# Probability-value products of a graph attention layer: four key blocks per run instead of two

## The chip, the cores and the metric

The kernel runs on one core of a Trainium2 chip. The metric is the device time of one execution in microseconds (us); lower is better. Times are compared as medians of several runs.

## What is computed

For each of 8 graphs of 1024 nodes with 512 features: a layer norm and a ReLU, 16-head attention whose scores get twice the dense `adj` matrix as bias, an output projection, and the residual. Rows of scores that are all zero would give zero, which the kernel handles with a factor on the row sum.

```python
h = jnp.maximum(_layernorm(x), 0.0)
q, k, v = (split_heads(h @ W.T) for W in (Wq, Wk, Wv))
a = einsum('bhnd,bhmd->bhnm', q, k) * 512 ** -0.5 + (adj + adj)[:, None]
p = softmax(a, axis=-1)
o = einsum('bhnm,bhmd->bhnd', p, v)
return x + merge_heads(o) @ Wo.T
```

## The kernel before, in words

Heads are taken in four groups of four (G = 4, J = 4 heads, `HD` = 32), queries in eight tiles of 128 rows (T = 8), keys in eight blocks of 128. Every engine has its own program, written out by hand, in the same order of "ticks": a batch has 256, a group 64, a query tile 8. Waits are on semaphores. The middle six batches are one loop; the first and the last are written out apart.

In an even tick TensorE makes one head's scores of a tile against all 1024 keys: two 512-column matrix multiplies into one of two score buffers (line 530). VectorE then adds the bias and takes the row's extreme (line 810, called the maximum below), and in the next odd tick ScalarE makes the exponentials into `probs` (line 650). Scores wait until the exponentials of the scores two before are done.

Ten ticks behind (`T_LAG`), in every tick, TensorE transposes one key block of the four heads' probabilities (line 495) into one of two buffers `blockT`, and a copy brings it to `probsT`: VectorE for blocks 1, 3 and 7 of a tile (line 819), ScalarE for the others (line 619). The transposes of a block wait for the copy of the block two before it, because they overwrite its buffer (lines 488 to 493). VectorE's program has the maximum of an even tick ahead of the copy of the odd tick after it, and work that retires a finished side unit at the end of a tick.

Twelve ticks behind (`PV_LAG`), in every odd tick, TensorE multiplies two key blocks with the values (`products`, line 505): per block four multiplies, one for each head, each in a 32-column strip of the array, two passes per multiply in the trace; they add up in `o_acc`. `probsT` is a ring of four blocks; a copy waits until the products of the block four before it are done.

Between these, `plan` (lines 48 to 76) puts "side" work of other steps into ticks, one unit at a time through one PSUM bank `side`: projections `k`, `q`, `vT` of the next group (four parts, three 512-column multiplies each, line 465), the transposes `v` (line 469) and, for the next batch's x tiles, `hT` (line 448), the row-sum factors `rT` and `rB` (lines 473, 476), and the output projection `o` of the batch before (line 481). `four(s)` puts four parts into ticks s to s + 3, `two(s)` two each into s and s + 1. In a tick TensorE's order is scores, transposes, side part, products. A side unit is retired by VectorE (`k` and `q`: low half, line 701, behind ScalarE's high half, lines 597 and 608; `hT` line 706; `rB` line 717; `o` line 721) or by ScalarE (`vT`, `v`), and the next unit's first part waits for that.

Of the kernel before, what the change touches and what calls it, by code (L numbers as in the profile page):

```python
# [8 lines left out]
ACT = mybir.ActivationFunctionType  # L9

P = 128
# [3 lines left out]
J = P // HD  # L15
# [19 lines left out]
PV_LAG = 12  # L35
# [93 lines left out]
def adj_gnn(nc, x, adj, wq, wk, wv, wo, ident_in, pick_in, out):  # L129
    with ExitStack() as ctx:  # L130
        def sb(name, shape, dt=F32):
            return ctx.enter_context(nc.sbuf_tensor(name, shape, dt))

        def psum(name, shape):
            return ctx.enter_context(nc.psum_tensor(name, shape, F32))

        def sem(name):
            return ctx.enter_context(nc.semaphore(name))
# [18 lines left out]
        v_sb = sb("v_sb", [P, 2, T, P])  # L157
        adj_sb = sb("adj_sb", [P, T, N])
        probs = sb("probs", [P, 2, J, N])
        probsT = sb("probsT", [P, 4, J * P])  # L160
        neg_max = sb("neg_max", [P, 2, T * J])
        row_sum = sb("row_sum", [P, 2, T * J])
        keep = sb("keep", [P, 16])
# [6 lines left out]
        blockT = psum("blockT", [P, 2, J * P])  # L170
# [49 lines left out]
        act_brought = sem("act_brought")  # L220
        dve_brought = sem("dve_brought")
        pv_done = sem("pv_done")
# [7 lines left out]
        def wait(eng, s, value):  # L230

            if not isinstance(value, int) or value > 0:
                eng.wait_ge(s, value)
# [42 lines left out]
        def brought(eng, i_tile, mi):  # L276

            if mi in DVE_BLOCKS:
                wait(eng, dve_brought, i_tile * len(DVE_BLOCKS) + DVE_BLOCKS.index(mi) + 1)
            else:  # L280
                acts = [m for m in range(8) if m not in DVE_BLOCKS]
                wait(eng, act_brought, i_tile * len(acts) + acts.index(mi) + 1)
# [155 lines left out]
        def _(pe):  # L438
# [60 lines left out]
            def products(tile, half_index, gi, t, mi):  # L499

                brought(pe, tile, mi)
                if mi == 0 and t % 4 == 0:
                    wait(pe, o_brought, half_index)
                for j in range(J):
                    last = nc.tensor.matmul(o_acc[j * HD:(j + 1) * HD, (t % 4) * P:(t % 4 + 1) * P],  # L505
                                            v_sb[:, gi % 2, mi, j * HD:(j + 1) * HD],
                                            probsT[:, mi % 4, j * P:(j + 1) * P],
                                            start=mi == 0, stop=mi == 7, tile_position=(0, j * HD))
                last.then_inc(pv_done, 1)

# [6 lines left out]
            def body(b, first, last):  # L517
                for tick in range(BSLOTS + (TAIL if last else 0)):
                    g, t, mi = tick // SLOTS, tick % SLOTS // 8, tick % 8
                    if tick < BSLOTS and mi % 2 == 0:  # L520
                        j = mi // 2
                        s = tick // 2
                        if t == 0:
                            for c in range(2):
                                wait(pe, k_stacked[c][j], (b * G + g + 1) * 16 * 4)
                        if t % 4 == 0:
                            wait(pe, q_stacked[t // 4][j], (b * G + g + 1) * 16 * 4)
                        wait(pe, exp_done, b * STEPS + s - 1)
                        for c in range(2):
                            mm = nc.tensor.matmul(scores[:, s % 2, c * D:(c + 1) * D],  # L530
                                                  q_stack[:, j, t * P:(t + 1) * P],
                                                  k_stack[:, g % 2, j, c * D:(c + 1) * D], start=True, stop=True)
                        mm.then_inc(qk_done, 1)
                    i = tick - T_LAG
                    if not (first and i < 0) and i < BSLOTS:
                        transposes(b * G * T + i // 8, i // 8 % T, i % 8)
                    for s, gu, u, p, end in PLAN:
                        if s != tick or not exists(gu, u, first, last):
                            continue
                        if u[0] == "hT":  # L540
                            bb, gg = b + 1, 0
                        elif u[0] in ("k", "q", "vT", "v"):
                            bb, gg = fed(b, gu, u)
                        elif u in (("rT", 1), ("rB", 1)):
                            bb, gg = b, gu - 1
                        else:
                            bb, gg = b, gu
                        side_part(bb, gg, u, p, end, unit_index(b, first, last, gu, u))
                    if tick % 2 == PV_LAG % 2:
                        continue  # L550
                    for i in (tick - PV_LAG - 1, tick - PV_LAG):
                        if not (first and i < 0) and i < BSLOTS:
                            products(b * G * T + i // 8, b * G * 2 + i // 32, i // SLOTS % G, i // 8 % T, i % 8)

# [14 lines left out]
        def _(act):  # L569
# [45 lines left out]
            def bring(tile, mi):  # L615

                act.wait_ge(block_done, tile * 8 + mi + 1)
                wait(act, pv_done, tile * 8 + mi - 3)
                nc.scalar.activation(probsT[:, mi % 4, :], blockT[:, mi % 2, :], ACT.Copy).then_inc(act_brought, 1)  # L619

            def bring_o(half_index, pv_count, o_used):

# [46 lines left out]
        def _(dve):  # L669
# [130 lines left out]
            def body(b, first, last):  # L800
                for tick in range(BSLOTS + (TAIL if last else 0)):
                    g, t, mi = tick // SLOTS, tick % SLOTS // 8, tick % 8
                    group_tick = tick % SLOTS
                    if tick < BSLOTS and mi % 2 == 0:
                        j, s = mi // 2, tick // 2
                        wait_apart(dve, qk_done, b * STEPS + s + 1)
                        if g == 0 and j == 0:
                            wait_apart(dve, adj_loaded[t], (b + 1) * 16)

                        nc.vector.tensor_tensor_reduce(  # L810
                            out=scores[:, s % 2, :], in0=scores[:, s % 2, :], in1=adj_sb[:, t, :], scale=-2.0,
                            scalar=BIG, op0=ALU.add, op1=ALU.min,
                            accum_out=neg_max[:, g % 2, t * J + j:t * J + j + 1]).then_inc(max_done, 1)
                    i = tick - T_LAG
                    if i % 8 in DVE_BLOCKS and not (first and i < 0) and i < BSLOTS:
                        tile, m = b * G * T + i // 8, i % 8
                        dve.wait_ge(block_done, tile * 8 + m + 1)
                        wait(dve, pv_done, tile * 8 + m - 3)
                        nc.vector.tensor_copy(probsT[:, m % 4, :], blockT[:, m % 2, :]).then_inc(dve_brought, 1)  # L819

                    for s, gu, u, _, _ in PLAN:
                        step = tick - (s - INVERT_STEPS - 1)
                        if u[0] == "rT" and 0 <= step < INVERT_STEPS and exists(gu, u, first, last):
                            gg = gu - 1 if u[1] == 1 else gu
                            invert(b, gg, u[1], rt_last(b, first, last, gu, u), step)
                    step = tick - (BSLOTS + 7)
                    if last and 0 <= step < INVERT_STEPS:
                        invert(b, G - 1, 1, unit_index(b, first, last, G - 1, ("rT", 0)) + 1, step)
                    if not last:
                        for t2, slots in enumerate(NORM_AT):  # L830
                            for step, s in zip((norm_stats, norm_moments, normalise), slots):
                                if s == tick:
                                    step(b + 1, t2)
                    for gu, u in units_ending(tick, first, last):
                        bb, gg = (b, gu)
                        if u[0] in ("k", "q", "vT", "v"):
                            bb, gg = fed(b, gu, u)
                        elif u[0] == "hT":
                            bb = b + 1
                        elif u[0] == "rB" and u[1] == 1:  # L840
                            bb, gg = (b, gu - 1) if gu > 0 else (b - 1, G - 1)
                        elif u[0] == "o":
                            bb = b - 1
                        retire(bb, gg, u, unit_index(b, first, last, gu, u),
                               split_index(b, gu, u) if u[0] in SPLIT else 0)
# [54 lines left out]
```

## Time and profile before

| what | value |
|---|---|
| median of three runs | 3134.8 us (3132.86 to 3136.98) |
| the profiled execution: its span | 3137.0 us |
| TensorE (PE) busy | 98% of the span |
| VectorE (DVE) busy | 67% |
| ScalarE (ACT) busy | 68% |

The span of the profiled execution is the only time that it has in the record; the median of the unprofiled runs is 2.2 us under it. Matrix multiplies are pipelined, and the ends in their rows are modelled, so the busy time of TensorE says little by itself: start-to-start times of its instructions are the sounder measure. PE in a row is the multiply, PEld the load of its stationary operand. In a timeline row, "x8" merges eight instructions in a row, and the number behind the start is their length from the first start to the last end. Where a stretch cuts a group, its row counts the instructions inside the stretch only.

### The profile page before, as it was taken

To read this page: it belongs to the slowest core of one execution; us is meant where nothing else is said; L and a number is where in the kernel's file an instruction comes from. 1 tells how busy PE (TensorE), PEld (TensorE's weight loads), DVE (VectorE), ACT (ScalarE), POOL (GpSimd) and SP (SyncE) were. 2 spreads that over 40 slices of the span, in tenths; PEclk is the share of its full clock that TensorE was granted. 3 is DMA by queue.
4 is the path that set the end of the run, shared out by engine and by line. 5 is a ranking of instruction groups with operands and counts; after the bars stand their busy time and mean duration, and the time that the engine had idled before them with its cause. 6 is when DMAs were issued, how large, how long until landed. Compare 5 with 4: busy or idle time off the path is not lost.

```text
span 3137.0 us, 83137 instructions
## 1 busy us (share of the span) xinstructions
PE 3063.6 (98%) x30272; PEld 2230.7 (71%) x30272; DVE 2093.9 (67%) x3781; ACT 2122.6 (68%) x3716; POOL 51.4 (2%) x132
## 2 busy tenths in 40 slices
PE   6999999999999999999999999999989999999999
PEld 4777767777677776777667776677766777767775
DVE  5667756677467774677656776567765677756675
ACT  4777756777467774677647776577765677757784
POOL 0000000000000000000000000000000000000000
PEclk8999999999999999999999999999999999999999
DMA  7322432224322243222432234322343223432221
GB/s 240 114 74 75 114 113 80 74 68 125 96 80 70 70 134 88 80 66 74 137 85 80 65 81 130 89 75 67 89 118 94 70 70 90 124 87 64 63 62 41
DMA packets 235499, 283.41 MB, mean 90 GB/s; under 512 B 38544, under 2 KB 133904, under 8 KB 234288
## 3 DMA queue, kind: packets, MB, share of 16 engines
q1 hardware_dynamic: 235056, 277.63, 31.9%
q8 instruction: 262, 4.29, 0.6%
q14 instruction: 181, 1.48, 0.2%
HBM read 120.19 MB, written 23.07 MB: 46 GB/s over the span
## 4 chain that ended last, share of the span: by engine, by line
PE 91%; issue 3%; SPq 2%; DVE 2%; DMA 1%; ACT 1%; DVEq 0%; ACTq 0%; POOL 0%; POOLq 0%
PE blockT L495 27%; PE scores L530 20%; PE o_acc L505 17%; PE side L465 16%; PE side L481 6%; SPq L332 2%; PE side L476 1%; PE scores L481 1%; PE side L469 1%; DVE probsT L819 1%; DMA xbuf<-in_x 1%; PE side L448 1%; ACT part_hi L597 0%; PE scores L465 0%; SPq L322 0%
## 5 line engine op out<-in xcount | busy, mean ns | idle before, releaser
L810 DVE CUSTOM_DVE_ANT_0 scores<-scores,adj_sb 128x1024 f32<-128x1024 f32 x1024 | 1260.6, 1231 | 743.8 <-PE scores L530 740.8
L650 ACT ACTIVATE probs<-scores,neg_max 128x1024 f32<-128x1024 f32 x1024 | 1141.7, 1115 | 270.8 <-DVE neg_max L810 220.1
L495 PE MATMUL blockT<-ident,probs 128*128 128x128 f32 x8192 | 1159.8, 274 | 8.0 <-DVE probsT L819 4.2
L619 ACT ACTIVATE probsT<-blockT 128x512 f32<-128x512 f32 x1280 | 753.9, 597 | 607.6 <-PE blockT L495 602.6
L495 PEld LDWEIGHTS blockT<-ident,probs 128*128 128x128 f32 x8192 | 985.9, 141 | 235.6 <-issue 32.2
L530 PE MATMUL scores<-k_stack,q_stack 128*128 128x512 f32 x2048 | 752.6, 449 | 34.7 <-issue 28.4
L505 PE MATMUL o_acc<-probsT,v_sb 128*32 128x128 f32 x16384 | 660.1, 279 | 0.4 <-ACT oT L625 0.4
L465 PE MATMUL side<-hT_hi,w_part 128*128 128x512 f32 x1488 | 622.8, 432 | 2.6 <-DMA w_part<-wv_split 2.6
L819 DVE COPY probsT<-blockT 128x512 f32<-128x512 f32 x768 | 526.5, 686 | 88.1 <-PE blockT L495 81.6
L505 PEld LDWEIGHTS o_acc<-probsT,v_sb 128*32 128x32 f32 x16384 | 385.3, 109 | 264.1 <-issue 207.2
L530 PEld LDWEIGHTS scores<-k_stack,q_stack 128*128 128x128 f32 x2048 | 306.6, 189 | 239.3 <-issue 218.7
L465 PEld LDWEIGHTS side<-hT_hi,w_part 128*128 128x128 f32 x1488 | 283.8, 191 | 40.1 <-issue 2.8
L465 PE MATMUL side<-hT_lo,w_part 128*128 128x512 f32 x744 | 293.3, 394 | 0.0
L481 PE MATMUL side<-wo_sb,oT 128*128 128x512 f32 x448 | 210.8, 593 | 0.0
L650 ACT ACTIVATION_READ_ACCUMULATOR probs<-scores,neg_max 128x1 f32 x1024 | 200.5, 196 | 0.0
L465 PEld LDWEIGHTS side<-hT_lo,w_part 128*128 128x128 f32 x744 | 144.0, 194 | 5.9
L810 DVE DVE_READ_ACCUMULATOR2_ANT neg_max<- 128x1 f32 x1024 | 145.3, 142 | 0.0
L701 DVE SCALAR_TENSOR_TENSOR part_lo<-side,part_hi 128x512 fp32r<-128x512 f32 x124 | 85.6, 691 | 75.6 <-ACT part_hi L608 40.9
L481 PEld LDWEIGHTS side<-wo_sb,oT 128*128 128x128 f32 x448 | 76.4, 190 | 53.5 <-issue 53.5
L721 DVE TENSOR_TENSOR xbuf<-side,xbuf 128x512 f32<-128x512 f32 x56 | 38.8, 692 | 66.0 <-PE side L481 66.0
L581 ACT ACTIVATE v_sb<-side 128x512 f32<-128x512 f32 x64 | 38.2, 597 | 30.4 <-PE side L465 26.9
L675 DVE BATCH_NORM_STATS2 stats<-xbuf 128x6 f32<-128x512 f32 x64 | 44.1, 689 | 21.7 <-DMA xbuf<-in_x 20.8
(62 smaller groups left out, 812.6 us busy)
## 6 DMA issues: line engine op xcount, KB each, us to landing
xbuf<-in_x SPq DMA_DIRECT2D x128, 256.0 KB, 3.2
adj_sb<-in_adj SPq DMA_DIRECT2D x64, 512.0 KB, 4.2
k_stack<-part_hi SPq DMA_DIRECT2D x504, 64.0 KB, 2.0
k_stack<-part_lo SPq DMA_DIRECT2D x504, 64.0 KB, 2.0
q_stack<-part_hi SPq DMA_DIRECT2D x504, 64.0 KB, 2.0
q_stack<-part_lo SPq DMA_DIRECT2D x504, 64.0 KB, 2.0
out<-xbuf SPq DMA_DIRECT2D x64, 256.0 KB, 2.1
w_part<-wk_split SPq DMA_DIRECT2D x31, 512.0 KB, 4.4
```

Of the source, the lines that this page charges most:

```text
L332: sp.dma_start(q_stack[quad * HD:(quad + 1) * HD, j, c * D:(c + 1) * D].bitcast(F32), rows[j * HD:(j + 1) * HD, :].bitcast(F32)).then_inc( ...
L465: last = nc.tensor.matmul(bank[:, :], weights[w], h[:, p, c * D:(c + 1) * D], start=p == 0 and i == 0, stop=p == KC - 1 and i == 2)
L481: last = nc.tensor.matmul(bank[:, :], oT[:, p, c * P:(c + 1) * P], wo_sb[:, p, :], start=p == 0, stop=p == KC - 1)
L495: last = nc.tensor.transpose(blockT[:, mi % 2, j * P:(j + 1) * P], probs[:, t % 2, j, mi * P:(mi + 1) * P], ident[:, :])
L505: last = nc.tensor.matmul(o_acc[j * HD:(j + 1) * HD, (t % 4) * P:(t % 4 + 1) * P], v_sb[:, gi % 2, mi, j * HD:(j + 1) * HD], probsT[:, mi ...
L530: mm = nc.tensor.matmul(scores[:, s % 2, c * D:(c + 1) * D], q_stack[:, j, t * P:(t + 1) * P], k_stack[:, g % 2, j, c * D:(c + 1) * D], st ...
L619: nc.scalar.activation(probsT[:, mi % 4, :], blockT[:, mi % 2, :], ACT.Copy).then_inc(act_brought, 1)
L650: nc.scalar.activation(probs[:, t % 2, j, :], scores[:, s % 2, :], ACT.Exp, bias=neg_max[:, g % 2, t * J + j:t * J + j + 1], scale=-1.0, a ...
L675: nc.vector.bn_stats(stats[:, :], xbuf[:, slot, :]).then_inc(stats_done, 1)
L701: nc.vector.scalar_tensor_tensor(parts[1], bank[:, :], 1.0 if kind == "k" else SCALE / 2, parts[0].bitcast(F32), ALU.mult, ALU.subtract).t ...
L810: nc.vector.tensor_tensor_reduce(out=scores[:, s % 2, :], in0=scores[:, s % 2, :], in1=adj_sb[:, t, :], scale=-2.0, scalar=BIG, op0=ALU.ad ...
L819: nc.vector.tensor_copy(probsT[:, m % 4, :], blockT[:, m % 2, :]).then_inc(dve_brought, 1)
```

## The change

`probsT` becomes a ring of eight blocks, one for each key block of a tile, and a copy waits only for the products of the block eight before it. The products run once in four ticks, in ticks with remainder 3, and take four key blocks in a row. The newest block of a run is still twelve ticks old; the oldest is fifteen instead of thirteen. The size of a scratch area for DMA descriptors is set to 1024 bytes.

```diff
-        probsT = sb("probsT", [P, 4, J * P])
+        probsT = sb("probsT", [P, 8, J * P])
...
-                                            probsT[:, mi % 4, j * P:(j + 1) * P],
+                                            probsT[:, mi, j * P:(j + 1) * P],
...
-                    if tick % 2 == PV_LAG % 2:
+                    if tick % 4 != (PV_LAG + 3) % 4:
                         continue
-                    for i in (tick - PV_LAG - 1, tick - PV_LAG):
+                    for i in range(tick - PV_LAG - 3, tick - PV_LAG + 1):
...
-                wait(act, pv_done, tile * 8 + mi - 3)
-                nc.scalar.activation(probsT[:, mi % 4, :], blockT[:, mi % 2, :], ACT.Copy).then_inc(act_brought, 1)
+                wait(act, pv_done, tile * 8 + mi - 7)
+                nc.scalar.activation(probsT[:, mi, :], blockT[:, mi % 2, :], ACT.Copy).then_inc(act_brought, 1)
...
-                        wait(dve, pv_done, tile * 8 + m - 3)
-                        nc.vector.tensor_copy(probsT[:, m % 4, :], blockT[:, m % 2, :]).then_inc(dve_brought, 1)
+                        wait(dve, pv_done, tile * 8 + m - 7)
+                        nc.vector.tensor_copy(probsT[:, m, :], blockT[:, m % 2, :]).then_inc(dve_brought, 1)
...
-    nc = bacc.Bacc("TRN2", target_bir_lowering=False, num_devices=1)
+    nc = bacc.Bacc("TRN2", target_bir_lowering=False, num_devices=1, dynamic_dma_scratch_size=1024)
```

## Rows read from the trace of the kernel before

**Rows 1.** The page: its head, busy us by engine, the chain that ended last.

```profile
span 3137.0 us, 83137 instructions
PE 3063.6 (98%) x30272; PEld 2230.7 (71%) x30272; DVE 2093.9 (67%) x3781; ACT 2122.6 (68%) x3716; POOL 51.4 (2%) x132
...
PE 91%; issue 3%; SPq 2%; DVE 2%; DMA 1%; ACT 1%; DVEq 0%; ACTq 0%; POOL 0%; POOLq 0%
```

**Rows 2.** The page's groups: line, engine, count | busy, mean ns | idle before, releaser.

```profile
L810 DVE CUSTOM_DVE_ANT_0 scores<-scores,adj_sb 128x1024 f32<-128x1024 f32 x1024 | 1260.6, 1231 | 743.8 <-PE scores L530 740.8
...
L505 PE MATMUL o_acc<-probsT,v_sb 128*32 128x128 f32 x16384 | 660.1, 279 | 0.4 <-ACT oT L625 0.4
```

**Rows 3.** Timeline, group 1, ticks 52 to 55: start, length, engine, line [idle before].

```profile
1371.23 0.73 PE L530 MATMUL scores<-k_stack,q_stack 128*128 128x512 f32 x2
...
1371.81 1.03 PE L495 MATMUL blockT<-ident,probs 128*128 128x128 f32 x8
1372.16 1.23 DVE L810 CUSTOM_DVE_ANT_0 scores<-scores,adj_sb 128x1024 f32<-128x1024 f32 x1 [0.27 <-PE scores L530]
...
1372.52 0.60 ACT L619 ACTIVATE probsT<-blockT 128x512 f32<-128x512 f32 x1 [0.53 <-PE blockT L495]
...
1372.77 0.64 PE L505 MATMUL o_acc<-probsT,v_sb 128*32 128x128 f32 x16
...
1373.32 0.69 DVE L819 COPY probsT<-blockT 128x512 f32<-128x512 f32 x1
...
1373.35 0.73 PE L530 MATMUL scores<-k_stack,q_stack 128*128 128x512 f32 x2
...
1373.91 1.03 PE L495 MATMUL blockT<-ident,probs 128*128 128x128 f32 x8
...
1375.45 0.73 PE L530 MATMUL scores<-k_stack,q_stack 128*128 128x512 f32 x2
```

**Rows 4.** Timelines on PE: multiplies between transposes; four scores in a row.

```profile
1303.80 0.60 PE L495 MATMUL blockT<-ident,probs 128*128 128x128 f32 x4
...
1304.93 0.60 PE L495 MATMUL blockT<-ident,probs 128*128 128x128 f32 x4
...
51.74 1.18 PE L530 MATMUL scores<-k_stack,q_stack 128*128 128x512 f32 x4
```

**Rows 5.** Timeline on PE that ends inside a run of products.

```profile
1307.69 0.53 PE L505 MATMUL o_acc<-probsT,v_sb 128*32 128x128 f32 x12
```

**Rows 6.** Timeline, group 1, ticks 4 to 7: a Q part retired, the copies, transposes.

```profile
1305.13 0.60 ACT L608 ACTIVATE part_hi<-side 128x512 fp32r<-128x512 f32 x1
...
1305.76 0.69 DVE L701 SCALAR_TENSOR_TENSOR part_lo<-side,part_hi 128x512 fp32r<-128x512 f32 x1 [0.27 <-ACT part_hi L608]
...
1306.37 0.68 DVE L819 COPY probsT<-blockT 128x512 f32<-128x512 f32 x1
...
1306.60 1.16 PE L495 MATMUL blockT<-ident,probs 128*128 128x128 f32 x8
```

**Rows 7.** Group 3: VectorE's wait for x; windows view (busy us, instructions).

```profile
1493.82 0.69 DVE L675 BATCH_NORM_STATS2 stats<-xbuf 128x6 f32<-128x512 f32 x1 [2.92 <-DMA xbuf<-in_x]
...
1493.00:1514.00 21.00, 19.67 (x220) 14.43 (x208) 19.75 (x38) 15.06 (x28) 3.15 (x8) 1.00 0.49 138
```

**Rows 8.** Timeline, group 1, ticks 13 to 15: a unit retired, the next begun.

```profile
1315.27 0.68 DVE L717 TENSOR_TENSOR oT<-side,oT 128x512 f32<-128x512 f32 x1
...
1316.64 0.47 PE L465 MATMUL side<-hT_hi,w_part 128*128 128x512 f32 x1
```

**Rows 9.** Timeline, group 3: a copy, then PE's loads behind a wait.

```profile
1501.15 0.68 DVE L819 COPY probsT<-blockT 128x512 f32<-128x512 f32 x1
...
1501.88 0.42 PEld L495 LDWEIGHTS blockT<-ident,probs 128*128 128x128 f32 x4 [1.16 <-DVE probsT L819]
...
1502.47 0.38 PEld L505 LDWEIGHTS o_acc<-probsT,v_sb 128*32 128x32 f32 x16 [0.17 <-ACT probsT L619]
```

**Rows 10.** Waits: engine, line, waited for: us in total, times, longest us.

```profile
PEld blockT L495 <- DVE probsT L819: 18.5, 46, 1.2
```

## The prediction, made before the result was known

> **What bounds the kernel now.** I read the page's busy table and chain first. TensorE is busy 3063.6 of 3137.0 us and carries 91% of the chain that ended last; VectorE and ScalarE are at 67% and 68% [rows 1]. A busy PE alone proves little, so next the waits: the 1024 row maxima on VectorE (line 810) sat idle 743.8 us before them, almost all of it for score products, while the products (line 505) waited 0.4 us in all [rows 2]. TensorE is the slow one. Then one stretch without any projection work, four "ticks" of the loop, in order of time [rows 3]: scores at 1371.23, eight transposes at 1371.81, products at 1372.77, scores at 1373.35, eight transposes, products, scores again at 1375.45. Nothing on TensorE waits for another engine; 4.22 us is what its own instructions take. So what is saved on TensorE's queue is won, until a wait that is hidden today comes up.
>
> I call four ticks 4k to 4k+3 a cycle, its scores S0 and S1, its transposed blocks A, B, C, D. Before: S0 A B P S1 C D P. After: S0 A B S1 C D PP. There are 64 cycles per batch, 8 batches, 512 in all (16384 pass records / 16 = 1024 runs of products become 512) [rows 2].
>
> **What goes.** From A to C it is 1373.91 - 1371.81 = 2.10 us now [rows 3]. Without the run of products that is two times four transposes and one pair of scores. Eight transposes last 1.03 and four 0.60 [rows 3, 4], so four more take 0.43 and eight 0.87. A score pair that follows products takes 1373.91 - 1373.35 = 0.56 [rows 3], but 512-column multiplies that follow transposes take 0.23 each: 1304.93 - 1303.80 = 1.13 for four transposes (0.44) and three of them [rows 4], and two more scores lengthen a row of scores from 0.73 to 1.18 [rows 3, 4]. So the pair will take 0.46, and A to C 1.33: C and D come 0.77 earlier.
>
> **What comes.** The other run of products doubles. Twelve of its sixteen passes take 0.53, all sixteen 0.64, so four passes cost 0.11 [rows 3, 5] and sixteen more 0.44. A joint between two blocks is already inside today's run, at this pace. The upper bound is a run that starts afresh: 1372.77 - 1371.81 = 0.96 against 0.87 shows 0.09 on entry, and a run lasts 0.58 to the next start, 0.14 over four steps of 0.11, but the exit is paid only once; 0.14 in all is the most, 71 us over 512. I take 0.44, which has the nearest row. Net: 0.77 - 0.44 = **0.33 us per cycle**, 170 us if nothing else moved.
>
> The Trainium skill, "TensorEngine Tiling (Array Packing)", section Key Properties, says that a change of tiling mode drains TensorE; the products use 128x32 tiles. The 0.09 on entry agrees. The page gives no price; by a drain alone the 0.10 that the scores lose behind it would not come back, and the sum would be that of rival 1.
>
> **What shows up instead.** Transposes of a block wait for the copy of the block two before it (lines 488 to 493): D for B, which VectorE always copies (blocks 3 and 7), and VectorE's program has the maximum of S0 ahead of that copy. In the cycle of rows 3 the maximum starts at 1372.16, the copy of B at 1373.32, ending 1374.01; 0.05 later PE can go on (a copy ended at 1501.83, the load it released began at 1501.88 [rows 9]). D is released 2.83 after S0. After the change D's turn is at 0.58 + 0.87 + 0.46 + 0.44 = 2.35. So it waits 0.48, where today it comes at 3.12. The products stand behind D on PE's queue and the next scores behind them; VectorE and ScalarE wait for those. Such a cycle lasts 2.83 + 0.44 + 0.09 + 0.58 + 0.44 = 4.38 instead of 4.22: **0.16 longer, not shorter**. C waits for A's copy on ScalarE, 1372.52 to 1373.12, so it is released 1.94 after S0, at its new turn of 1.91.
>
> Any part of 0.44 or more in ticks 4k to 4k+2 covers this (it moves D, not B's copy). The plan (lines 48 to 76), per middle batch:
> - 14 cycles have no cover, 2, 5, 5 and 2 in the four groups. Nine have nothing, five only the 0.11 of a single transpose.
> - 5 cycles have a K or Q part that ends at tick 4k. There VectorE first makes the low half (line 701, behind ScalarE's line 608), and only then copies B: 1305.76, then 1306.37 to 1307.05 [rows 6]. D starts at 1307.10 already waiting 0.06, so all of 0.77 becomes a wait.
> - 5 cycles, ticks 12 to 31 of the last group (one is also uncovered): VectorE waits 2.92 for x to arrive and is then busy 19.75 of 21.00 us [rows 7]. It sets the pace; I take no gain and no loss. Bounds: the full 1.65 gained, or the 1.54 lost that waits of 0.35 to 0.77 in each would give.
> - 2 cycles of that group with a transposed x tile at tick 4k: the same order as with K, less cover lost; 0.5 each, between 0.35 and 0.77.
> - Side units wait for the previous one to be retired. One retired by line 717 at 1315.95 with the next part at 1316.64 [rows 8]; 0.77 earlier leaves 0.13 to wait. Three such, and two output units at about 0.2: 0.8 per batch.
>
> **Sum.** Per batch: 59 x 0.33 = 19.5 gained; lost 8 x 0.48 + 5 x 0.37 = 5.7 (13 uncovered), 5 x 0.77 = 3.9, 1.0, 0.8, together 11.4. Net 8.1, by 8 batches 65 us. In the last batch the last group has no parts for a next batch, so 12 cycles more are uncovered: 12 x 0.48 = 5.8, less the group's usual 1.4 (one of 0.37, two of 0.5) and 5 x 0.33 won in ticks 12 to 31, 3 us back; the tail without scores about 1. 65 - 4 = 61. The profiled span is 3137.0 and the median 3134.8, so the difference is carried over: 3134.8 - 61 = **3074 us**.
>
> Answers without a price: the ring of eight must be there, and no copy waits for it, since a slot's last products are in the cycle before. The newest block in a run is still 12 ticks old, so the o_acc copy comes at the same tick. The smaller DMA scratch makes room; the kernel starts its DMAs from SP and none from POOL, and its addresses move, no transfer. If that did slow the stacking of K or Q, scores at a group's start would wait.
>
> One bound more: the instruction rate. Behind a wait that ended at 1501.88, PE issued 8 and 32 instructions by 1502.85 [rows 9]: 24 ns each or better. Eight and 64 in the new run need 21 or better; at 24 they would be 0.2 us late in some 18 waiting cycles per batch, 30 us. The Trainium skill, "TensorE: Matmul & The Clock Gate", opening table, gives a queue of 64, so a run of 64 behind D could not all stand ready; no run here shows it.
>
> **Rivals.**
> 1. The scores keep their slow start (only entry and exit are saved): 0.23 per cycle, waits 0.10 smaller. 59 x 0.23 = 13.6 less 9 is 4.6 per batch, 37 us, less 4: 3102. Against: three multiplies behind transposes in rows 4. Chance 0.15.
> 2. The joint costs a fresh start: 59 x 0.19 = 11.2 against 11.4: 3139. Against: rows 5. Chance 0.08.
> 3. Slower: VectorE becomes the path. S0 and S1 come 1.45 apart, then 2.9, and a copy such as line 701 or 717 ahead of B's copy delays D in covered cycles too. At 0.77 (rows 6) in half of the 39 covered cycles: 15 against the net 8.1, 6.9 per batch, 55 us: 3190. It decides when more than a quarter of them (8.1 / 0.77 = 10.5) wait so. For: rows 7. Against: the idle time of VectorE before its maxima in rows 2, and today only 46 transposes' loads waited for its copies, 18.5 us [rows 10]. Chance 0.12.
> 4. D does not wait, as copies come sooner: 3134.8 - 170 = 2965. Against: rows 3. Chance 0.05.
>
> **Chances.** My forecast 0.55, the rest 0.05 spread. A measurement here tells 0.2% (6.3 us). Faster: 0.55 + 0.15 + 0.05 + 0.03 = 0.78. Same: rival 2 and a little, 0.10. Slower: 0.12. Range: from 3030 (the five cycles' gain 12, and waits of D smaller by half, 32) to 3140, which takes in rivals 1 and 2.
>
> **What the profile would show.** 512 runs of 32 passes of some 0.9 us; scores directly behind transposes with 0.46; loads of line 495 idle for "DVE probsT L819", about 110 us and some 200 times, where 18.5 stood; cycles without parts near 4.38 us, those with cover 0.33 shorter. I am wrong if those idle times are small (then faster), if they stand in covered cycles as well, or if a run takes over 1.1 us.

## The result, and the profile after

The changed kernel takes 3083.0 us (median, 3081.4 to 3084.5) where the kernel before took 3135.9 (3132.9 to 3140.0): a ratio of 0.9828 with a 95% interval of 0.9814 to 0.9842, 53 us or 1.7% faster. The profiled spans are 3137.0 and 3082.6 us.

The lines of the page that answer to [rows 1] and [rows 2]:

```profile
span 3082.6 us, 83133 instructions
...
PE 2941.4 (95%) x30272; PEld 2258.2 (73%) x30272; DVE 2072.7 (67%) x3781; ACT 2113.7 (69%) x3716; POOL 52.1 (2%) x132
...
PE 81%; issue 7%; DVE 6%; ACT 3%; SPq 1%; DMA 1%; DVEq 1%; ACTq 0%; POOL 0%; POOLq 0%
...
L810 DVE CUSTOM_DVE_ANT_0 scores<-scores,adj_sb 128x1024 f32<-128x1024 f32 x1024 | 1257.9, 1229 | 718.9 <-PE scores L530 716.8
...
L505 PE MATMUL o_acc<-probsT,v_sb 128*32 128x128 f32 x16384 | 553.6, 276 | 0.0
```

The view of waits (engine, line, waited for: us in total, times, longest us), the line that answers to [rows 10]:

```profile
PEld blockT L495 <- DVE probsT L819: 109.9, 192, 1.1
```

TensorE is no longer alone on the chain: it has fallen from 91% to 81%, and VectorE and ScalarE, at 2% and 1% before, now hold 6% and 3%. The products' busy time fell from 660.1 to 553.6 us for the same number of passes. The loads of the transposes waited 18.5 us for VectorE's copies, 46 times; now it is 109.9 us, 192 times.

One uncovered cycle of the changed kernel, the same place as [rows 3] (timeline, group 1, ticks 52 to 55):

```profile
1348.14 0.73 PE L530 MATMUL scores<-k_stack,q_stack 128*128 128x512 f32 x2
...
1348.71 1.03 PE L495 MATMUL blockT<-ident,probs 128*128 128x128 f32 x8
1349.07 1.23 DVE L810 CUSTOM_DVE_ANT_0 scores<-scores,adj_sb 128x1024 f32<-128x1024 f32 x1 [0.65 <-PE scores L530]
...
1349.50 0.71 PE L530 MATMUL scores<-k_stack,q_stack 128*128 128x512 f32 x2
...
1350.07 0.66 PE L495 MATMUL blockT<-ident,probs 128*128 128x128 f32 x4
...
1350.22 0.69 DVE L819 COPY probsT<-blockT 128x512 f32<-128x512 f32 x1
...
1350.96 0.66 PE L495 MATMUL blockT<-ident,probs 128*128 128x128 f32 x4 [0.23 <-DVE probsT L819]
...
1351.54 1.08 PE L505 MATMUL o_acc<-probsT,v_sb 128*32 128x128 f32 x32
...
1352.55 0.50 PE L530 MATMUL scores<-k_stack,q_stack 128*128 128x512 f32 x1
```

To be seen: the scores at 1349.50 stand directly behind eight transposes; C begins at 1350.07; D, whose turn would be 0.44 later, at 1350.51, begins at 1350.96, 0.05 after B's copy has ended (1350.22 + 0.69). The run of 32 passes lasts 1.01 to the next scores. From scores to scores it is 4.41 us where it was 4.22.

Three kinds of cycles side by side, in the windows view (stretch, its length, busy us and instructions of PE, PEld, DVE, ACT, POOL, then granted clock and DMA). The first is a cycle with three Q parts (group 1, ticks 0 to 3), the second one with a Q part that ends at tick 4, the third one has none. Before:

```profile
1296.92:1303.23 6.31, 6.31 (x65) 4.66 (x62) 4.12 (x10) 4.85 (x9) 0.00 (x0) 1.00 0.01 4
1303.23:1308.26 5.03, 5.03 (x59) 3.72 (x56) 3.82 (x9) 3.28 (x6) 0.00 (x0) 1.00 0.29 84
1371.23:1375.45 4.22, 4.22 (x56) 3.22 (x53) 3.68 (x7) 3.32 (x7) 0.00 (x0) 1.00 0.39 94
```

After:

```profile
1275.51:1281.48 5.97, 5.97 (x65) 4.78 (x61) 4.01 (x8) 4.60 (x9) 0.00 (x0) 1.00 0.02 4
1281.48:1286.96 5.48, 4.81 (x60) 3.75 (x56) 4.10 (x10) 3.60 (x7) 0.00 (x0) 1.00 0.37 108
1348.14:1352.55 4.41, 4.18 (x56) 3.15 (x52) 3.31 (x6) 3.13 (x8) 0.00 (x0) 1.00 0.32 76
```

The covered cycle is 0.34 shorter and TensorE is busy in all of it. The other two are longer, 0.45 and 0.19, and TensorE stands idle in them, 0.67 and 0.23 us, at the full clock. (This idle time is shorter than the waits read from start times below, because the ends of the multiplies in the rows are modelled.)

### The profile page after: what moved, and what is told of

Read it like the earlier page. It is cut to its first block, busy times and chain, and to the rows that moved or that the text cites. A ratio compares the mean times of both kernels' runs of the same rounds, so it can differ in the third digit from the quotient of the medians.

```text
span 3082.6 us, 83133 instructions
## 1 busy us (share of the span) xinstructions
PE 2941.4 (95%) x30272; PEld 2258.2 (73%) x30272; DVE 2072.7 (67%) x3781; ACT 2113.7 (69%) x3716; POOL 52.1 (2%) x132
## 4 chain that ended last, share of the span: by engine, by line
PE 81%; issue 7%; DVE 6%; ACT 3%; SPq 1%; DMA 1%; DVEq 1%; ACTq 0%; POOL 0%; POOLq 0%
PE blockT L495 23%; PE side L465 16%; PE o_acc L505 16%; PE scores L530 15%; PE side L481 6%; DVE probsT L819 3%; PE side L476 1%; SPq L332 1%; PE scores L481 1%; PE side L469 1%; DVE scores L810 1%; DVE neg_max L810 1%; ACT hT_hi L575 1%; ACT probs L650 1%; ACT part_hi L608 1%
## 5 line engine op out<-in xcount | busy, mean ns | idle before, releaser
L495 PE MATMUL blockT<-ident,probs 128*128 128x128 f32 x8192 | 1192.2, 275 | 65.4 <-DVE probsT L819 59.7
L495 PEld LDWEIGHTS blockT<-ident,probs 128*128 128x128 f32 x8192 | 973.9, 141 | 341.2 <-DVE probsT L819 109.9
L530 PE MATMUL scores<-k_stack,q_stack 128*128 128x512 f32 x2048 | 741.8, 444 | 37.7 <-issue 32.4
L505 PE MATMUL o_acc<-probsT,v_sb 128*32 128x128 f32 x16384 | 553.6, 276 | 0.0
L505 PEld LDWEIGHTS o_acc<-probsT,v_sb 128*32 128x32 f32 x16384 | 415.9, 109 | 125.9 <-issue 107.4
L530 PEld LDWEIGHTS scores<-k_stack,q_stack 128*128 128x128 f32 x2048 | 323.4, 190 | 175.2 <-issue 153.6
L871 POOL TENSOR_SCALAR var_eps<-moments 128x1 f32<-128x1 f32 x64 | 14.6, 228 | 2569.5 <-DVE moments L680 2569.4
```

The source lines that it names most:

```text
L495: last = nc.tensor.transpose(blockT[:, mi % 2, j * P:(j + 1) * P], probs[:, t % 2, j, mi * P:(mi + 1) * P], ident[:, :])
L530: mm = nc.tensor.matmul(scores[:, s % 2, c * D:(c + 1) * D], q_stack[:, j, t * P:(t + 1) * P], k_stack[:, g % 2, j, c * D:(c + 1) * D], st ...
```

## The experiments

Where cycles are compared below, their length is the time from one S0 to the next in the trace, averaged over the six batches of the loop.

**The ring without the longer runs.** Two of the change's three parts, the ring of eight and the small scratch area:

```diff
-                    if tick % 4 != (PV_LAG + 3) % 4:
+                    if tick % 2 == PV_LAG % 2:
                         continue
-                    for i in range(tick - PV_LAG - 3, tick - PV_LAG + 1):
+                    for i in (tick - PV_LAG - 1, tick - PV_LAG):
```

> The changed kernel with the runs of two blocks back: ring of eight and small scratch alone. My theory (the gain is TensorE's, from merged runs; no copy ever waited for the ring): as the kernel before, 3136 within 6 us, 0 saved. Rival (the longer ring itself frees the copies and pays for part of the gain): 3085 to 3125.

3134.3 us beside 3137.3 for the kernel before, ratio 0.999 (0.998 to 0.9999). The cycles of the loop batches outside the stretch with late x tiles and the loop's ends are as long as before to 0.01 us. Together the two parts give some 3 us, 0.1%, and none of it in the cycles where the merged runs gain; the ring is what lets the runs be merged.

**Copies given to other engines.** Nothing but the blocks that VectorE copies:

```diff
-DVE_BLOCKS = (1, 3, 7)
+DVE_BLOCKS = (0, 1, 5)
```

> The changed kernel with VectorE copying key blocks 0, 1 and 5 of a tile instead of 1, 3 and 7: block B of each cycle goes to ScalarE, whose program has that copy ahead of the exponentials, so it is not behind the maximum. Theory (D waits for B's copy behind the maximum, 0.44 to 0.53 in an uncovered cycle, 0.77 where a K or Q part is retired): B released 2.42 after S0 at D's turn of 2.35, so 0.41 back in 14 cycles, 0.76 in 5, and about 1.5 in the group with x tiles, 11 per batch: 2995 to 3010. Rival (VectorE as a whole is the path in these cycles, whatever the order of its copies; it has the same three copies per tile): 3075 to 3090.

3013.3 us, ratio to the kernel before 0.9606 (0.959 to 0.9622): 70 us faster than the changed kernel, with the same number of copies on each engine. The same cycle as above:

```profile
1319.46 0.73 PE L530 MATMUL scores<-k_stack,q_stack 128*128 128x512 f32 x2
...
1320.02 1.03 PE L495 MATMUL blockT<-ident,probs 128*128 128x128 f32 x8
...
1320.74 1.08 ACT L619 ACTIVATE probsT<-blockT 128x512 f32<-128x512 f32 x2 [0.99 <-PE blockT L495]
...
1321.39 1.14 PE L495 MATMUL blockT<-ident,probs 128*128 128x128 f32 x8
...
1322.46 1.08 PE L505 MATMUL o_acc<-probsT,v_sb 128*32 128x128 f32 x32
...
1323.47 0.50 PE L530 MATMUL scores<-k_stack,q_stack 128*128 128x512 f32 x1
```

ScalarE copies A and B one behind the other (x2), both done at 1321.82, and C and D run on as one row of eight. The cycle lasts 4.01 us, 0.40 less than in the changed kernel; in the uncovered cycles of the loop batches it is 0.20 less than before instead of 0.21 more, and where a K or Q part ends at tick 4k 0.35 less instead of 0.45 more. Against the changed kernel that is 0.41 and 0.80 us, where 0.41 and 0.76 were expected. (The uncovered cycles still miss 0.13 of the 0.33: B's copy ends 2.36 after S0, and 2.37 after S0 is D's turn, 0.44 behind C, so with the 0.05 until PE can go on D still comes a little late.) So it was the order of the maximum, the retiring and B's copy in VectorE's program on which D waited. The result is 3 us short of the range that was expected: two cycles of the last group, ticks 24 to 27 and 52 to 55, became 1.1 us longer each. In the third batch the trace shows both:

```profile
1074.15 0.65 PE L448 MATMUL side<-ident,xbuf 128*128 128x128 f32 x4 [0.61 <-DVE hT_lo L706]
...
1076.95 0.65 PE L448 MATMUL side<-ident,xbuf 128*128 128x128 f32 x4 [0.71 <-DVE hT_lo L706]
```

```profile
1111.70 0.69 DVE L701 SCALAR_TENSOR_TENSOR part_lo<-side,part_hi 128x512 fp32r<-128x512 f32 x1 [2.34 <-ACT part_hi L608]
...
1112.31 1.22 DVE L810 CUSTOM_DVE_ANT_0 scores<-scores,adj_sb 128x1024 f32<-128x1024 f32 x1
...
1113.45 1.28 DVE L819 COPY probsT<-blockT 128x512 f32<-128x512 f32 x2
...
1114.19 1.25 PE L495 MATMUL blockT<-ident,probs 128*128 128x128 f32 x8 [1.04 <-DVE probsT L819]
```

At ticks 24 to 27 each x tile's transposes wait until VectorE has retired the x tile before (line 706). At ticks 52 to 55 the next A and B wait for VectorE's copies of C and D (x2), which stand behind a maximum and behind the low half of a Q part; that low half had waited 2.34 us for ScalarE's high half.

**The same copies, runs of two blocks.** The same line in the kernel before.

```diff
-DVE_BLOCKS = (1, 3, 7)
+DVE_BLOCKS = (0, 1, 5)
```

> The kernel before with the same moved copies. Theory (in the kernel before D comes 0.35 after the copy is there, so nothing waits): little, 3110 to 3140, the difference coming from the few cycles with a K or Q part or with x tiles. Rival (moving the copies is worth as much by itself, merged runs or not): 3045 to 3060.

3159.7 us, ratio 1.0073 (1.0056 to 1.0089): slower by 22, outside both expectations. What gains 70 us with runs of four loses 22 with runs of two. Per loop batch 2.8 us are lost, half of it in the first three groups, in cycles like this one (timeline, group 1, ticks 58 to 61), and half in the last group, 1.07 of it at the ticks 52 to 55 named above:

```profile
1386.87 1.28 DVE L819 COPY probsT<-blockT 128x512 f32<-128x512 f32 x2
...
1386.90 0.73 PE L530 MATMUL scores<-k_stack,q_stack 128*128 128x512 f32 x2
...
1387.61 0.42 PEld L495 LDWEIGHTS blockT<-ident,probs 128*128 128x128 f32 x4 [0.41 <-DVE probsT L819]
...
1388.21 0.42 PEld L495 LDWEIGHTS blockT<-ident,probs 128*128 128x128 f32 x4 [0.18 <-DVE probsT L819]
```

Now VectorE copies C and D (x2), behind the maximum of S1, and the next cycle's A and B wait for them. With runs of two there is as little time from C to the next A as from A to C; with one run of 32 passes there it has 0.44 us more. A run of products is also the cover of the wait behind it: the place where it is taken away must get the fast copies, and the place where it is doubled can have the slow ones.

**A small copy ahead of B's copy.** It costs VectorE time just ahead of the copy that D was said to wait for (`delay` has four slots, `i` counts the blocks):

```diff
+        delay = sb("delay", [P, 4, P])
...
+                        if m in (3, 7):
+                            nc.vector.tensor_copy(delay[:, i // 4 % 4, :], ident[:, :])
                         dve.wait_ge(block_done, tile * 8 + m + 1)
```

> The changed kernel with a small copy (128x128) on VectorE ahead of B's copy, about 0.2 us. Theory: the some 26 cycles of a batch in which D waits get longer by all of it, 26 x 0.2 x 8 = 42 us, the covered ones by nothing: 3110 to 3135. Rival 1 (D's wait is not VectorE's order): 3083. Rival 2 (VectorE is the path everywhere): 512 x 0.2 = 102, 3185.

3113.7 us, ratio 0.9924 (0.9908 to 0.9941): 31 us over the changed kernel. The line's group (busy, mean ns):

```profile
L819 DVE COPY delay<-ident 128x128 f32<-128x128 f32 x512 | 113.0, 221 | 0.0
```

The copy is 0.22 long and holds up the next instruction by 0.14. In the loop batches every cycle is either longer by 0.09 to 0.15 (29 of 64) or by at most 0.01 (35): the uncovered ones, those with a lone transpose, those with a K or Q part ending at tick 4k and the two early ones with an x tile are all in the first set, and 28 of the 30 plainly covered ones in the second; the two others are ticks 40 to 43 of the middle groups. This is a map of where D waits, and for these kinds it is the one drawn from the plan. 29 cycles by 0.13 by eight batches are 30 us.

**The same small copy, runs of two blocks.**

> The kernel before with the same small copy ahead of the copies of blocks 3 and 7, which cost 0.14 in each waiting cycle of the changed kernel (31 us over the changed one). Theory (two runs cover the copy by 0.35 in uncovered cycles; only cycles with a K or Q part or late x tiles wait): 1.4 per batch or less, 3137 to 3150. Rival (the small copy slows VectorE as such, with or without merged runs): 3137 + 31 = 3168.

3140.3 us beside 3137.9, ratio 1.0008 (0.9998 to 1.0017), in which the small scratch area is also set. Only the five cycles with a K or Q part and one late in the last group got 0.14 longer; the uncovered ones by 0.00. So in the kernel before the cover hides at least these 0.14 of the 0.35 that [rows 3] show, and in the changed kernel it is gone.

**Block 0 back to ScalarE.**

```diff
-DVE_BLOCKS = (1, 3, 7)
+DVE_BLOCKS = (1, 4, 5)
```

> As the second experiment, but VectorE copies blocks 1, 4 and 5, so block 0 goes to ScalarE as well. In the second experiment two cycles of the last group became 1.1 us longer each; in both VectorE's copy of block 0 came 2.2 to 3.0 after its transposes. Theory (it is the place of that copy behind a late maximum): both go back, and blocks 4 lose a little in other cycles: 2995 to 3010. Rival (those two cycles are late for another reason, a full ScalarE or the side unit): 3010 to 3030.

3014.6 us, ratio 0.9611 (0.9595 to 0.9627): no gain over 3013.3. The theory did not hold. The cycle at ticks 52 to 55 of the last group loses 0.49 instead of 1.08 against the changed kernel, but the one behind it 0.49 as well, and the one at ticks 24 to 27 still 0.94. The trace has half of the theory right at ticks 52 to 55: A no longer waits there, but B still waits for VectorE's copy of D, block 1, at the same late place (third batch):

```profile
1112.59 0.66 PE L495 MATMUL blockT<-ident,probs 128*128 128x128 f32 x4 [0.60 <-DVE probsT L819]
```

Ticks 24 to 27 are late for the x tiles before them, as in the second experiment, and not for block 0. No run took out either wait.

**Only two copies on VectorE.**

```diff
-DVE_BLOCKS = (1, 3, 7)
+DVE_BLOCKS = (1, 5)
```

> As the second experiment, but VectorE copies only blocks 1 and 5 (both D of their cycle), ScalarE six of eight. Theory (order in the programs decides, not the load): 2990 to 3010, ScalarE busy some 75%. Rival (ScalarE becomes full in cycles without parts, 3.6 us of its work in 4.0): 3020 or more.

3010.8 us, ratio 0.9598 (0.9582 to 0.9614), the fastest of all: 127 us less than the kernel before, 72 less than the changed one. With six of eight copies on ScalarE it is no slower than with five, so the load was not the matter. It lies just above the range expected, for the two places named above.

**A break without scores behind it.** The run of four is split by the transposes of D: S0 A B S1 C P D P.

```diff
+                    if tick % 4 == 3:
+                        for i in (tick - PV_LAG - 3, tick - PV_LAG - 2):
+                            if not (first and i < 0) and i < BSLOTS:
+                                products(b * G * T + i // 8, b * G * 2 + i // 32, i // SLOTS % G, i // 8 % T, i % 8)
                     i = tick - T_LAG
...
-                    for i in range(tick - PV_LAG - 3, tick - PV_LAG + 1):
+                    for i in (tick - PV_LAG - 1, tick - PV_LAG):
```

> The changed kernel with the run of four blocks split in two by the transposes of D: S0 A B S1 C P D P. This prices a break behind which transposes come instead of scores, and puts products ahead of D, where D waited. Theory: a covered cycle pays entry 0.09 and exit 0.09 and little else, 0.2 more than the changed kernel's (0.13 shorter than before); a cycle in which D waited has 0.67 of cover again, so it is also 0.13 shorter than before, 0.33 shorter than the changed one where nothing covers, 0.57 with a K or Q part: 39 x 0.2 - 14 x 0.33 - 5 x 0.57 - about 2 = -1.7 per batch, 3060 to 3080. Rival 1 (a break costs 0.33 whatever comes behind it): all cycles back at the length before, 3130 to 3140. Rival 2 (D waits for something other than B's copy, so that products ahead of it are lost time): 3100 to 3125.

3126.6 us, ratio 0.997 (0.9957 to 0.9982): 47 us above the range of the theory, and in neither rival's. The covered cycles are only 0.04 shorter than before, where 0.13 was expected: a break costs 0.29 here, so most of the 0.33 per cycle is the break's, whether scores or transposes come behind it. Timeline, group 1, ticks 54 and 55:

```profile
1366.92 0.66 PE L495 MATMUL blockT<-ident,probs 128*128 128x128 f32 x4
1367.51 0.64 PE L505 MATMUL o_acc<-probsT,v_sb 128*32 128x128 f32 x16
1368.08 0.66 PE L495 MATMUL blockT<-ident,probs 128*128 128x128 f32 x4
1368.66 0.65 PE L505 MATMUL o_acc<-probsT,v_sb 128*32 128x128 f32 x16
```

The four transposes between two runs take 0.58 from start to start, where four more in a row take 0.43 [rows 3, 4]. The other half of the expectation held in direction: with products ahead of D again, the cycles with a K or Q part are as long as before (0.00, against 0.45 longer in the changed kernel) and the uncovered ones 0.04 longer (against 0.21), where 0.13 shorter was expected for both; 0.09 of that is the dearer break.

## Why the prediction was right, step by step

The forecast was 3074 us with 61 us saved, in a range from 3030 to 3140; 3083 came out, 53 saved. The direction, the mechanism of the gain and that of the main loss were the ones described. The cycle with a Q part that ends at tick 4k, after (timeline, group 1, ticks 5 to 7):

```profile
1283.19 0.60 PE L495 MATMUL blockT<-ident,probs 128*128 128x128 f32 x4
...
1283.54 0.71 PE L530 MATMUL scores<-k_stack,q_stack 128*128 128x512 f32 x2
...
1284.02 0.69 DVE L701 SCALAR_TENSOR_TENSOR part_lo<-side,part_hi 128x512 fp32r<-128x512 f32 x1 [0.28 <-ACT part_hi L608]
1284.09 0.60 PE L495 MATMUL blockT<-ident,probs 128*128 128x128 f32 x4
1284.63 0.68 DVE L819 COPY probsT<-blockT 128x512 f32<-128x512 f32 x1
...
1285.36 0.66 PE L495 MATMUL blockT<-ident,probs 128*128 128x128 f32 x4 [0.67 <-DVE probsT L819]
```

Term by term, per batch, mean of the six loop batches, change of a cycle in us:

| cycles | count | predicted each | measured each |
|---|---|---|---|
| covered | 30 | -0.33 | -0.32 |
| uncovered | 8 | +0.15 | +0.21 |
| only a single transpose as cover | 5 | +0.04 | +0.02 |
| a K or Q part ends at tick 4k | 5 | +0.44 | +0.45 |
| an x tile at tick 4k, early | 2 | +0.17 | +0.25 |
| late x tiles | 5 | 0 | -0.15 |
| a side unit waits for the one before | 5 | -0.17 | -0.08 |
| last three and first one of the loop | 4 | -0.33 | -0.11 |
| sum | 64 | -8.1 | -6.7 |

("Predicted each" is the wait that the text gives less the gain of 0.33. The late cycle that is also uncovered is counted with the late ones only.)

So the six loop batches saved 40.5 us where 48.6 were forecast. The first and the last batch, with the ends of the program, saved 13.9 by the profiled spans where 12.4 were forecast: their uncovered cycles grew less (last section).

- **The gain of 0.33 per merged run** held to 0.01 on the mean; 25 of the 30 covered cycles lie between 0.31 and 0.34. A pair of scores behind transposes costs 0.46: in the cycle above the pair stands between transposes at 1283.19 and 1284.09, 0.90 for four transposes (0.44) and the pair. The run of 32 takes 1.01 against 1.02. The row length of such a run is 1.08 (0.64 and 0.44), so the "some 0.9 us" named for it did not follow from the prediction's own sum. Rivals 1 and 2, which each took one part of this back, are refuted by the covered cycles; the split run showed that the price is a break's as a whole, and not that of scores in particular.
- **D's wait for B's copy** held in place and size: released 2.82 after S0 (1350.96 - 1348.14), forecast 2.83. With a Q part D starts at 1285.36, where its turn was 1284.09 + 0.44: a wait of 0.83, of which 0.06 is old and 0.77 new, as forecast. The loads' idle time for VectorE's copies was forecast at 110 us in 200 times and came out at 109.9 in 192; in the 30 covered cycles of the loop batches there is none of it. Rival 3, waits in covered cycles too, and rival 4, no wait, fall with it; the moved copies and the small copy show that in these cycles it is VectorE's copy of B that D waits for.
- **Mis-sized: the uncovered cycles** by 0.06. D came when it was forecast, but from D to the next scores it takes 1.59 (1350.96 to 1352.55) where 0.44 + 0.09 + 1.02 = 1.55 stood in the sum: the first transposes after a wait take 0.66 for four instead of 0.60 (row at 1350.96). Seven of the eight cycles grew by 0.19 or 0.20, one, at ticks 56 to 59 of the first group, by 0.32. The mean of the single transposes hides a spread too: four cycles grew by 0.08 or 0.09, and the fifth, in the last group, got 0.26 shorter.
- **Near in size, with a second wait: the early x tiles.** They grew by 0.25 where 0.17 was forecast. D was forecast to wait for B's copy. In the trace the second x tile's transposes, ahead of D, wait for VectorE to retire the first (timeline, third batch), and B's copy ends at 1075.11, 0.05 before D starts, so that the two waits end together:

```profile
1074.43 0.68 DVE L819 COPY probsT<-blockT 128x512 f32<-128x512 f32 x1
...
1074.64 0.65 PE L448 MATMUL side<-ident,xbuf 128*128 128x128 f32 x4 [0.28 <-DVE hT_lo L706]
...
1075.16 0.66 PE L495 MATMUL blockT<-ident,probs 128*128 128x128 f32 x4
```

  The small copy ahead of B's copy made these cycles 0.14 longer, so the copy counts there too.
- **Mis-sized: the side units.** 0.8 per batch was forecast; the five cycles lost 0.25 each, 1.3.
- **Missing: the ends of the loop's body.** The last three cycles and the first won 0.11 each instead of 0.33, 0.9 per batch. The first of these three, ticks 52 to 55, shows a wait that the prediction's list did not have: it looked at D waiting for B, and here B waits for VectorE's copy of the D before it, which is behind the low half of a Q part and a maximum (third batch):

```profile
1139.93 0.42 PEld L495 LDWEIGHTS blockT<-ident,probs 128*128 128x128 f32 x4 [0.35 <-DVE probsT L819]
```

  The step from the last cycle's S0 to the next batch's first was 9.60 us and is 10.13. With the ring alone, where TensorE's order is as before, it is 10.05 already, so most of this rise is not the merged runs' doing. In the kernel before the five steps of one execution differ by 1.5 us among themselves. The cause of this part stays open.
- **Held at zero: the late x tiles.** They won 0.15 each on the mean, and so they did with the ring alone, where nothing about TensorE's order had changed. But not in the same cycles: in order, 0, -0.23, -0.52, 0 and 0 with the ring alone, and -0.06, -0.56, -0.57, 0 and +0.43 in the changed kernel, so the merged runs gained and lost here as well. The 0.77 per batch, which the forecast did not have, made up for more than a third of what the other terms lacked: that part of the nearness is luck. (The bounds given for these cycles do not follow either: waits of 0.35 to 0.77 in each, less the 1.65 gained, lose 0.1 to 2.2, not 1.54.)

## What to carry to other kernels

When a short run of one tile shape is merged with the next, the gain is the whole break, which can be read from start-to-start times on either side of it, not from busy time; but the run that goes away was also cover, so before merging list each wait that it covered and how much is left. Here the release time of the covered copy, measured from the last thing that both engines agree on (the scores), gave D's new start to 0.01 us. List the waits in both directions: B also waits for the D before it. And once a wait appears, look whether another engine has the same copy earlier in its program: moving it was worth more than the merge (70 us against 53), though without the merge it cost 22.

## What the runs showed of the hardware that was not expected

- One handover between engines is slower inside the loop. From scores to the start of the maximum it is 0.93 us in a loop batch (1348.14 to 1349.07) and 0.77 in the first batch, which is written out apart with waits against constants (scores at 210.09):

```profile
210.09 0.73 PE L530 MATMUL scores<-k_stack,q_stack 128*128 128x512 f32 x2
...
210.86 1.23 DVE L810 CUSTOM_DVE_ANT_0 scores<-scores,adj_sb 128x1024 f32<-128x1024 f32 x1 [0.48 <-PE scores L530]
```

  These are also the medians of all maxima that waited, in each of the six loop batches and in the first and the last batch. In the first and the last batch the uncovered cycles grew by 0.04 or 0.05 each instead of 0.21. A wait against a register's value is not enough to explain it: VectorE's copies (line 819) wait so in the loop too, and those that waited for transposes start 0.04 after their end in the loop and outside. What the maximum has besides is the function `wait_apart` (lines 235 to 240), which in the loop puts an increment of a semaphore between the wait and the maximum. The trace has it 152 times on VectorE in each loop batch and in no other (view of line 240: count, length in ns, first and last start):

```profile
L240 DVEq EVENT_SEMAPHORE  x912: 21/21/21, 398.5 to 2683.5; - x183
```

  It starts 0.15 ahead of a maximum that waited, which is about the difference. No run took it out, so this is argued and not shown.
- A break between runs of 128x32 and 128x128 tiles costs 0.29 to 0.33 us as a whole: the entry of 0.09 that was read before is less than a third of it.
